# Packing the context rows of a float32 cross-attention kernel into five full products

**Profiler page.** How to read it: one execution, slowest core, us unless ns; L and a number is a source line. 1 busy time by engine, 2 the same in 40 slices (tenths; PEclk the granted TensorE clock), 3 DMA queues, 4 the chain that set the end, 5 groups by cost and what they waited for, 6 DMA issues and landing times. The chain is left out here.

```text
span 1260.6 us, 24405 instructions
## 1 busy us (share of the span) xinstructions
PE 1181.2 (94%) x7917; PEld 1065.2 (85%) x7917; DVE 921.7 (73%) x1652; ACT 832.0 (66%) x1465; POOL 377.4 (30%) x413
## 2 busy tenths in 40 slices
PE   7999999999999999999878999974999999999995
PEld 6989999999999999999766877863889889889885
DVE  1477787877777777777656777763888888888883
ACT  2377778787788787877645445532577777777764
POOL 2000000000000000000011455455176676676675
PEclk9999999999999999999999999976999999999998
DMA  4497999899989876565310111113565566566563
GB/s 172 159 296 227 247 245 249 242 258 237 255 239 251 238 222 190 183 196 176 82 51 1 35 50 46 42 55 113 176 161 154 141 171 161 142 165 171 145 151 36
DMA packets 103989, 205.77 MB, mean 163 GB/s; under 512 B 18665, under 2 KB 45553, under 8 KB 103922
## 3 DMA queue, kind: packets, MB, share of 16 engines
q1 hardware_dynamic: 81010, 166.78, 42.5%
q0 software_dynamic: 22912, 38.17, 15.7%
HBM read 164.93 MB, written 42.12 MB: 164 GB/s over the span
## 5 line engine op out<-in xcount | busy, mean ns | idle before, releaser
L493 DVE TENSOR_TENSOR n_lo<-n_raw,n_hi 112x1024 fp32r<-112x1024 f32 x128 | 156.3, 1221 | 15.0 <-ACT n_hi L368 14.7
L631 PE MATMUL ps_m<-v_hi,w_hi 128*128 128x256 f32 x512 | 150.2, 293 | 4.5 <-DVE w_lo L498 4.5
L498 DVE TENSOR_TENSOR w_lo<-ps_v,w_hi 128x512 fp32r<-128x512 f32 x128 | 87.8, 686 | 89.1 <-ACT w_hi L380 89.1
L1474 POOL DMA_DIRECT2D r_xs<-a_bias_row x40 | 24.5, 612 | 412.2 <-PE ps_s L598 412.2
L631 PE MATMUL ps_m<-v_hi,w_lo 128*128 128x256 f32 x512 | 144.8, 283 | 0.0
L631 PE MATMUL ps_m<-v_lo,w_hi 128*128 128x256 f32 x512 | 144.8, 283 | 0.0
L598 PE MATMUL ps_s<-halves,g_hi 128*128 128x404 f32 x512 | 141.5, 357 | 0.2 <-DVE halves L488 0.2
L1815 POOL DMA_INDIRECT out<-e_y,e_token x64 | 112.7, 1761 | 83.8 <-ACT e_y L1869 66.3
L368 ACT ACTIVATE n_hi<-n_raw 112x1024 fp32r<-112x1024 f32 x128 | 135.0, 1055 | 1.1 <-DMA n_raw<-ctxN 1.1
L488 DVE TENSOR_TENSOR halves<-stage,halves 128x1616 fp32r<-128x1616 f32 x64 | 117.8, 1841 | 14.8 <-ACT halves L361 14.8
L1890 ACT ACTIVATE stage<-e_ps_u,e_gub 128x512 f32<-128x512 f32 (+1 forms) x96 | 59.3, 618 | 103.2 <-PE e_ps_u L2031 58.6
(11 more groups left out here) (282 smaller groups left out, 3360.2 us busy)
## 6 DMA issues: line engine op xcount, KB each, us to landing
stage<-ctxT SPq DMA_DIRECT2D x64, 808.0 KB, 6.6
n_raw<-ctxN SPq DMA_DIRECT2D x64, 448.0 KB, 5.7
n_raw<-ctxN SPq DMA_DIRECT2D x64, 384.0 KB, 6.8
e_gu_raw<-gu SPq DMA_DIRECT2D x48, 512.0 KB, 5.0
r_xs<-a_bias_row POOLq DMA_DIRECT2D x40, 514.0 KB, 4.6
e_dn_raw<-dn SPq DMA_DIRECT2D x24, 512.0 KB, 4.4
e_x_raw<-r_xs SPq DMA_DIRECT2D x16, 514.0 KB, 5.0
rows<-ws_w SPq DMA_DIRECT2D x4, 1024.0 KB, 6.6
```

Source lines behind the costliest of these rows:

```text
L493: dve.tensor_tensor(n_lo[b][:, :, :], n_raw[c % 2][:, :, b, :], n_hi[b][:, :, :].bitcast(F32), ALU.subtract).then_inc(n_lo_done, 1)
L498: dve.tensor_tensor(w_lo[c % 2][:, :, :, b, :].rearrange("p h k q -> p k h q"), ps_v[b][:, :].rearrange("p (k h q) -> p k h q", k=CT, h=2) ...
L631: mm = pe.matmul(ps_m[:, 0:D], x[:, h, k, :, :], y[:, ft, :], start=c == 0 and h == 0 and k == 0 and i == 0, stop=c == CH - 1 and h == 1 a ...
```

**Old kernel.**

| | before |
|---|---|
| median of 3 runs | 1265.15 us (1259.91 to 1267.33) |
| profiled execution, its own time | 1262.29 us |
| its span in the trace | 1260.6 us |
| PE busy | 1181.2 us (94%) |
| DVE busy | 921.7 us (73%) |
| ACT busy | 832.0 us (66%) |
| POOL busy | 377.4 us (30%) |
| DMA, mean over the span | 163 GB/s |

**Task.**

```python
# ctx: 32 batches x 1601 rows x 256; 200 windows of 16 rows, 8 rows apart
seq = jnp.pad(ctx, ((0, 0), (0, conv_seqlen - seqlen), (0, 0)))
windows = seq[:, idx, :]                                   # (32, 200, 16, 256)
summary = windows.reshape(bsz, nwin, dim * SUMMARY_LEN)
summary = jnp.einsum('bnf,mf->bnm', summary, ws_w)
qk = jnp.einsum('bnm,hm->bnh', summary, qa_wk)
qv = jnp.einsum('bnm,hm->bnh', summary, qa_wv)
q_scores = jax.nn.softmax(jnp.einsum('qh,bnh->bqn', qa_q, qk) * scale, axis=-1)
memory = jnp.einsum('bqn,bnh->bqh', q_scores, qv)
h = h + _rmsnorm2d(memory, mn_w)
x = x + _rmsnorm2d(h, hn_w)
x = x + attn(layernorm(x), ...)                            # latent attention
x = x + ffn(layernorm(x), ...)                             # experts
```

**Modification.**

`blocks` takes five matmuls instead of six. The first 128 rows keep their three products. The other 73 rows are laid out by the host as 64 rows and three copies of the last 9 (91 partitions, `ctxR`), and are split so that one tile of operands holds several terms at once:

- one product has the high probabilities of the 64 rows on partitions 0 to 63 and once more on 64 to 127, against a tile with the rows' high halves (a copy, by GpSimd) above their low halves (VectorE);
- the other has the low probabilities of the 64 rows against their high halves, and, on partitions 64 to 90, high, high and low probabilities of the nine rows against their low, high and high halves.

For this VectorE copies parts of the probabilities ahead of the transpose (`copy_rest`, four copies per pair) and makes the mixed tiles after it (three operations of 128 or 64 partitions x 256 in `copy_pt`). Its split of the context rows becomes two operations of 512 columns in place of one of 1024. GpSimd gets two operations per batch and quarter (`pack`: a subtraction of 9 x 512, a copy of 64 x 512), and the clearing of the table is interleaved with them, three pieces per pair. The row buffers are released by the matmuls (`pw_done`) and no longer by the low halves (`n_lo_done`). The host lays both row planes out so that a partition's 2 x 512 numbers are contiguous. Outside of the cross-attention, the gate-and-up weights of the experts' second unit are loaded after that unit's rows, and the scatter of tile 13 is put ahead of the copy of tile 15.

```diff
-NROW = 112
-NREST = 96
-NBLK = NROW + NREST
+FULL, HALF = 128, 64
+REST = NWIN + 1 - FULL - HALF
+COPIES = 3
+PACKED = HALF + COPIES * REST
+NBLK = FULL + HALF + REST
...
+        pt_both, pt_mix = pt_hi[:, 2:4], pt_lo[:, 2:4]
...
             def load_n(t, c):
-                for rows, kt in ((NROW, 0), (NREST, 1)):
-                    sp.dma_start(n_raw[c % 2][0:rows, kt],
-                                 io["ctxN"][bass.ds(2 * t, 2), kt * NROW:kt * NROW + rows, c * CF:(c + 1) * CF]
-                                 .rearrange("b p f -> p b f")).then_inc(n_landed[c % 2], 16)
+                for plane, (rows, name) in enumerate(((FULL, "ctxN"), (PACKED, "ctxR"))):
+                    sp.dma_start(n_raw[c % 2][0:rows, plane], io[name][bass.ds(t, 1), c].rearrange("o p b f -> p (o b) f"))\
+                      .then_inc(n_landed[c % 2], 16)
+
+            def free_n(t, c):
+                sp.wait_ge(pw_done, 2 * CH * t + 2 * (c - 1))
...
-                    sp.wait_ge(n_lo_done, 2 * CH * t + 2 * (c - 1))
+                    free_n(t, c)
...
+            def pack(t, c, b):
+                pool.wait_ge(n_hi_done, 2 * CH * t + (2 * c + b + 1))
+                r = slice(HALF, HALF + REST)
+                pool.tensor_tensor(n_hi[b][r, 1, :], n_raw[c % 2][r, 1, b, :], n_hi[b][r, 1, :].bitcast(F32),
+                                   ALU.subtract).then_inc(packed, 1)
+                pool.tensor_copy(n_lo[b][0:HALF, 1, :], n_hi[b][0:HALF, 1, :]).then_inc(packed, 1)
+
+            def pair(t, clears):
+                for c in range(CH):
+                    for b in range(2):
+                        pack(t, c, b)
+                    if c < clears:
+                        routing.clear(pool, lent, CLEARED * t + (c - CLEARED))
...
             def split_n(t, c, b):
                 dve.wait_ge(n_hi_done, 2 * CH * t + (2 * c + b + 1))
-                dve.tensor_tensor(n_lo[b][:, :, :], n_raw[c % 2][:, :, b, :], n_hi[b][:, :, :].bitcast(F32),
+                dve.tensor_tensor(n_lo[b][:, 0, :], n_raw[c % 2][:, 0, b, :], n_hi[b][:, 0, :].bitcast(F32),
                                   ALU.subtract).then_inc(n_lo_done, 1)
+                dve.tensor_tensor(n_lo[b][HALF:P, 1, :], n_raw[c % 2][0:HALF, 1, b, :],
+                                  n_hi[b][0:HALF, 1, :].bitcast(F32), ALU.subtract).then_inc(half_lo_done, 1)
...
+            def copy_rest(t):
+                dve.wait_ge(exp_done, t + 1)
+                if not (isinstance(t, int) and t == 0):
+                    dve.wait_ge(pt_ready, t)
+                for h in range(2):
+                    at = 1 - h + FULL
+                    dve.tensor_copy(prob_x[:, h, 0:HALF], prob[:, at:at + HALF]).then_inc(prob_copied, 1)
+                    rest = prob[:, at + HALF:at + HALF + REST].rearrange("p (o r) -> p o r", o=1)
+                    dve.tensor_copy(prob_x[:, h, HALF:PACKED].rearrange("p (o r) -> p o r", o=COPIES),
+                                    rest.to_broadcast([P, COPIES, REST])).then_inc(prob_copied, 1)
...
+                dve.wait_ge(pt_lo_done, t + 1)
+                dve.tensor_scalar(pt_mix[:, :, :], pt_mix[:, :, :].bitcast(F32), pick[:, 0:1], None, ALU.mult)\
+                   .then_inc(pt_mixed, 1)
+                dve.wait_ge(pt_mixed, 3 * t + 1)
+                dve.scalar_tensor_tensor(pt_mix[:, :, :], pt_both[:, :, :].bitcast(F32), pick[:, 1:2],
+                                         pt_mix[:, :, :].bitcast(F32), ALU.mult, ALU.add).then_inc(pt_mixed, 1)
+                dve.wait_ge(pt_mixed, 3 * t + 2)
+                dve.tensor_copy(pt_both[HALF:P, :, :], pt_both[0:HALF, :, :]).then_inc(pt_mixed, 1)
...
                     else:
                         copy_w(t, c, 0)
                         if not last:
+                            copy_rest(t + 1)
                             split_n(t + 1, 0, 0)
                             copy_pt(t + 1)
...
-                i = 0
-                for kt in range(2):
-                    for x, y in hi_lo_products(pt_hi, pt_lo, n_hi[b], n_lo[b]):
-                        mm = pe.matmul(ps_w[b][:, :], x[:, kt, b, :, :], y[:, kt, :], start=i == 0, stop=i == 5)
-                        i += 1
+                for i, (x, y) in enumerate(hi_lo_products(pt_hi, pt_lo, n_hi[b], n_lo[b])):
+                    pe.matmul(ps_w[b][:, :], x[:, b, :], y[:, 0, :], start=i == 0, stop=False)
+                pe.wait_ge(half_lo_done, 2 * CH * t + (2 * c + b + 1))
+                pe.wait_ge(packed, 2 * (2 * CH * t + (2 * c + b + 1)))
+                if b == 0 and c == 0:
+                    pe.wait_ge(pt_mixed, 3 * t + 3)
+                pe.matmul(ps_w[b][:, :], pt_both[:, b, :], n_lo[b][:, 1, :], start=False, stop=False)
+                mm = pe.matmul(ps_w[b][:, :], pt_mix[:, b, :], n_hi[b][:, 1, :], start=False, stop=True)
                 mm.then_inc(pw_done, 1)
...
             def transpose_prob(t):
                 pe.wait_ge(exp_done, t + 1)
+                pe.wait_ge(prob_copied, 4 * t + 4)
...
-                for kt in range(2):
-                    for h in range(2):
-
-                        mm = pe.transpose(ps_p[0:NROW, :].rearrange("p (k b h q) -> p k b h q", k=2, b=2, h=2)
-                                          [:, kt, :, h, :],
-                                          prob[:, 1 - h + kt * NROW:1 - h + (kt + 1) * NROW], ident[:, :])
+                planes = ps_p[:, :].rearrange("p (k h q) -> p k h q", k=4, h=2)
+                for h in range(2):
+                    pe.transpose(planes[:, 0:2, h, :], prob[:, 1 - h:1 - h + FULL], ident[:, :])
+                    mm = pe.transpose(planes[:, 2:4, h, :], prob_x[:, h, :], ident[:, :])
                 mm.then_inc(pt_ready, 1)
...
+                if n == NTILE + 2:
+                    routing.scatter(pool, n - 5)
                 if 3 <= n < NTILE + 3:
                     keep(n - 3)
-                if n >= 5:
+                if n >= 5 and n != NTILE + 2:
                     routing.scatter(pool, n - 5)
...
+    n = ctx.reshape(PAIRS, 2, NT, CH, CF).transpose(0, 3, 2, 1, 4)
+    rest = [n[:, :, FULL:FULL + HALF]] + COPIES * [n[:, :, FULL + HALF:NBLK]]
```

More of the change, by code:

```diff
@@ L186, in cross_attention @@
         t_lo = [halves[:, 2 + i] for i in range(2)]
-        n_raw = [sb(f"n_raw{i}", [NROW, 2, 2, CF]) for i in range(2)]
-        n_hi = [sb(f"n_hi{i}", [NROW, 2, CF], F32R) for i in range(2)]
-        n_lo = [sb(f"n_lo{i}", [NROW, 2, CF], F32R) for i in range(2)]
+        n_raw = [sb(f"n_raw{i}", [P, 2, 2, CF]) for i in range(2)]
+        n_hi = [sb(f"n_hi{i}", [P, 2, CF], F32R) for i in range(2)]
+        n_lo = [sb(f"n_lo{i}", [P, 2, CF], F32R) for i in range(2)]
         attention_weights.place_staged_bias(n_raw[0][:, :, :, :].rearrange("p k b f -> p (k b f)"))
@@ L196, in cross_attention @@
         w_lo = [sb(f"w_lo{i}", [P, 2, CT, 2, S], F32R) for i in range(2)]
-        pt_hi = sb("pt_hi", [NROW, 2, 2, 2, S], F32R)
-        pt_lo = sb("pt_lo", [NROW, 2, 2, 2, S], F32R)
+        pt_hi = sb("pt_hi", [P, 4, P], F32R)
+        pt_lo = sb("pt_lo", [P, 4, P], F32R)
+        pt_both, pt_mix = pt_hi[:, 2:4], pt_lo[:, 2:4]
+        pick = sb("pick", [P, 2])
+        prob_x = sb("prob_x", [P, 2, P])
         pw = [sb(f"pw{i}", [P, CF]) for i in range(2)]
-        prob = sb("prob", [P, 1 + 2 * NROW])
+        prob = sb("prob", [P, 2 + NWIN])
         other = sb("other", [P, NWIN])
@@ L205, in cross_attention @@
         den = sb("den", [P, 1])
-        a1 = sb("a1", [P, DK, S])
+        a1, qa_q = [x[:, 0:DK * S].rearrange("p (k q) -> p k q", k=DK) for x in (score, other)]
         rden = sb("rden", [P, PAIRS])
         ws = rows[:, :, :].rearrange("p (s m x) d -> p s m (x d)", s=2, m=DK)
-        qa_q = sb("qa_q_sb", [P, DK, S])
         qa_wk, qa_wv = [x[:, :].rearrange("p (k d) -> p k d", k=DK) for x in pw]
@@ L250, in cross_attention @@
         pt_hi_done = sem("pt_hi_done")
+        pt_mixed = sem("pt_mixed")
+        prob_copied = sem("prob_copied")
+        half_lo_done = sem("half_lo_done")
+        packed = sem("packed")
         pt_lo_done = sem("pt_lo_done")
@@ L291, in _ @@
                 if c >= 2:
-                    sp.wait_ge(n_lo_done, 2 * (c - 1))
+                    free_n(0, c)
                 load_n(0, c)
@@ L301, in _ @@
                     load_t(t + 1, c)
-                    sp.wait_ge(n_lo_done, 2 * CH * t + 2 * (c - 1))
+                    free_n(t, c)
                     load_n(t, c)
             for c in range(CH):
-                sp.wait_ge(n_lo_done, 2 * CH * (PAIRS - 1) + 2 * (c - 1))
+                free_n(PAIRS - 1, c)
                 load_n(PAIRS - 1, c)
@@ L314, in _ @@
         def _(pool):
-            tiles = [n_raw[0][NREST:NROW, 1, :, :], n_raw[1][NREST:NROW, 1, :, :], prob[:, :], ident[:, :]]
+            tiles = [n_raw[0][HALF:P, 1, :, :], n_raw[1][HALF:P, 1, :, :], prob_x[:, :, :], prob[:, :], ident[:, :]]
             for i, tile in enumerate(tiles):
@@ L321, in _ @@
```

(60 more changed lines are left out.)

**Estimate beforehand.** TensorE, busy 100 of 100 us, was taken to bound the cross-attention. 29.4 - 20 + 3 - 1 gave 11 us, 9 taken from the median: 1256 us, between 1240 and 1271.

**After the run.** Change in run time: +7.1%.

| | before | after |
|---|---|---|
| median | 1266.18 us (1259.91 to 1267.33, 4 runs; the fourth was timed beside after) | 1355.71 us (1351.46 to 1361.12, 4 runs) |
| ratio to before | | 1.0715, 95% interval 1.0685 to 1.0746 |
| profiled execution | 1262.29 us | 1361.12 us |
| first transpose of the probabilities | 68.7 us | 70.7 us |
| a pair, mean of 15 (first to last of those transposes) | 35.66 us | 41.25 us |

The account below looks back on a forecast made before the run.

Parts of the forecast that it names:

- One matmul of six goes: Cross-attention, TensorE: one of six ps_w matmuls of 0.23 us goes; 128 fewer are 29.4 us, 1.84 us per pair.
- 1.35 us per pair are given back at its end: End of each pair: stall and later low half return some 1.35 of 1.84 us at 15 ends, 20 us in all.
- TensorE's one named wait, ahead of each pair's transposes: Pair's end: TensorE arrives about 0.46 us earlier, the chain doesn't, and four copies come first: about 1.0 us of stall.
- The four small copies: Pair's end, before the transposes of the probabilities: DVE makes four small copies first, estimated at 0.5 us.
- the start cost 2 (forecast 1): Before the first pair of the cross-attention: one more stall, costing 1 us.
- A few more waits: Cross-attention: POOL's work rises to about half, block products wait for it, buffers release later; 9 us taken instead of 11.
- The strongest way to the other side: Block groups: POOL's two operations or later loads late in most quarters, 0.3 us in each of 128, 38 us, giving 1285 us.
- The row buffers are released 2 us later: Cross-attention loads: row buffers released some 2 us later while DMA is 0.92 busy, a reason for a few more waits.
- The scatter of tile 13 put into an idle time of 3.83 us: Before the last copy, POOL idle 3.83 us: scattering tile 13 there brings the experts' start forward by about 3 us.

**Why the prediction was wrong.**

The main cause of the measured 7% is GpSimd's subtraction of nine rows, 512 columns wide, 128 times. With that one operation cut to 8 columns from the second pair on, the kernel took 1257.65 us instead of 1355.71; with GpSimd's copy cut as well, 1255.77 us, 0.5% faster than before. The subtraction reads SBUF while VectorE subtracts two SBUF tiles, and the two engines then run by turns. That these turns make the larger part of the loss was shown by a run that had GpSimd's full work on tiles which TensorE never waits for: 1315.75 us, some 60 of the 100 us by plain times.

- *One matmul of six goes, 29.4 us or 1.84 us per pair.* Right as far as the rows go: TensorE was the bound, and its matmuls are still 0.23 us apart in after. No run took this term by itself.
- *1.35 us per pair are given back at its end, so 0.49 are left.* Right, once the blocking is away: with GpSimd's two operations cut to 8 columns a pair took 35.21 us instead of 35.66, a gain of 0.45, so 1.39 of the 1.84 were given back. Of these, 0.76 us are TensorE's one named wait, ahead of each pair's transposes, forecast at about 1.0; the rest has no wait of TensorE to its name. The four small copies took 0.46 us in all, estimated at 0.5. That this kernel took 1255.8 us, as the forecast's 1256 had it, is partly luck: it was 7 us below its own before, where the forecast took off 9. Against the profiled run of before its fifteen pairs gained 7 us and the part behind the cross-attention 3, while the start cost 2 (forecast 1) and the last pair 1.
- *A few more waits, since POOL goes from 7% to half and each block product waits for it.* This is the step that failed. POOL did go to 55%, but it was weighed only as a wait of TensorE for POOL's results, and priced, with the later release of the buffers, at 2 us; that it would stretch VectorE's operations stood at nothing. The nine-row subtraction cost about 98 us (1355.71 against 1257.65), and what it took first of all was VectorE's time. A pair has 27.5 us of busy VectorE before (0.77 of 35.66) and 30.0 with the added operations but a short GpSimd (0.85 of 35.21); with the whole change it is 39.5 (0.958 of 41.25), more than the 35.2 us which a pair takes without them. The 9.5 us of difference are VectorE's operations stretched by the turns: the 128 x 512 subtraction has a median of 1.51 us instead of 0.69, a TENSOR_SCALAR of 128 x 256 has 1.21 instead of 0.35.
- *The strongest way to the other side: POOL's operations late in most quarters, 38 us more, 1285 us.* The sum is off: 38 on top of 1256 are 1294. The right engine, but another mechanism, and 70 us short of what was measured. TensorE waited for VectorE's low half of `w` (35 us of the 540 between 100 and 640 us) and for the mixed probabilities (16 us); no wait for POOL stands in that list. Only when VectorE's second subtraction was cut to 8 columns did one appear, for GpSimd's copy, 8 us from 200 to 600 us.
- *The row buffers are released 2 us later, with DMA 0.92 busy.* No loss from it was seen: with all of that in place and GpSimd's operations short, the DMA share is 0.77 and TensorE stands for no load.
- *The scatter of tile 13 put into an idle time of 3.83 us brings 3 us.* Nearly right in sum (2.1 us), for another reason. POOL issued the last scatter 24.4 us after the copy of tile 14 before and 22.9 after; VectorE's indices became the next wait, as the rows below show. From that scatter to the first product of the experts it was 12.3 us and is 9.7, with the second unit's weights loaded later. The first products came 229.9 us after the end of the cross-attention and come after 227.8; of these 2.1 us, 0.8 are left at the end of the span (616.9 and 616.1 us).

The timeline of POOL in after, from the last scatter of tile 13 over the copy of tile 15 to the next scatter; the idle time has moved behind the copy:

```profile
948.49 0.97 POOL L1551 DMA_INDIRECT r_xs<-r_xf,r_index  x1 [0.30 <-issue]
949.47 0.40 POOL L1042 COPY r_xf<-a_xf 128x256 f32<-128x256 f32 x1
952.51 0.98 POOL L1551 DMA_INDIRECT r_xs<-r_xf,r_index  x1 [2.64 <-DVE r_index L1247]
```

How full VectorE is, and which of the stretched operations TensorE waits for, both enter into what the turns cost. The kernel before, with the same GpSimd work set aside and waited for by nobody, had VectorE at 89% instead of 77%, and TensorE still at 100; its time was 1270.4 us beside 1263.1. The change first raised VectorE's own work and then laid the turns on top. But room on VectorE alone is not enough: with its second subtractions (64 x 512) in the kernel after cut to 8 columns it was busy 87%, less than those 89, and TensorE still fell to 92.

On where these turns come from, the Trainium skill ("SBUF — State Buffer", section "Who interferes with whom") says that GpSimd's ports to SBUF are VectorE's second pair, an exclusive lock: a VectorE operation with two SBUF inputs contends with a GpSimd instruction that reads SBUF, not with one that only writes. The runs agree: the two-SBUF subtraction is stretched (a maximum of 1.78 for 0.68 us), the one with a PSUM input is not (0.66 to 0.69), and beside GpSimd's memsets the 112 x 1024 subtraction of the kernel before stays at 1.21 to 1.23 us. The same section says that a VectorE operation with one SBUF input in a two-port mode contends as well; the TENSOR_SCALAR from 0.35 to 1.21 us fits that.

What stays open: with GpSimd's full work added beside the path, in the kernel after, somewhat over half of the loss came (1315.75 us, 1.037 of before; GpSimd had two short operations more in that run, so this is an estimate). The rest appears when its results are the ones waited for. With each of VectorE's second subtractions (64 x 512) cut to 8 columns, about half of the loss stayed (1310.03 us, 1.033), with waits for the mixed probabilities and for GpSimd's copy. That these are turns which now lie on TensorE's own path is argued from the waits, not separated by a run. A part of the rest may be TensorE's clock, which averaged 0.98 of full speed from 100 to 640 us in after and 1.00 from 200 to 600 us in those two runs; 11 us is the most that it can have cost there, by an estimate from the 2% of 540 us. In the last pair, which took 14 us more, TensorE's granted clock was also lower: 0.77 from 700 to 745 us, against 0.96 in the matching stretch of before and 1.00 with the short GpSimd operations; it follows stretches in which TensorE stood, and its share of the 14 us was not measured.

**What to carry to other kernels.**

Before work that reads SBUF is given to an idle GpSimd, count VectorE's operations that take two SBUF inputs in the same stretch: here the two ran by turns, so VectorE's work and these turns together have to fit under the bound. That they fit is needed but not enough: with VectorE at 87% and TensorE waiting for the stretched operations, 3.3% were still lost. Nine partitions cost GpSimd hardly less per column than 128 (1.29 us for 9 x 512 are 2.5 ns per column, 0.74 us for another two-input operation of 128 x 256 are 2.9), so a subtraction of nine rows may be dearer than the matmuls it saves. VectorE's operation that reads PSUM and GpSimd's memsets did not collide here.

**What was not expected of the hardware.**

- A subtraction of 9 x 512 on GpSimd takes 1.26 to 1.29 us at the least, and at 8 columns a mean of 0.54; one of a single number had a median of 1.14 us beside a busy VectorE and 0.19 when free. Even this smallest read waited for its turn.
- VectorE is stretched too, not only GpSimd: a 0.68 us operation that starts during GpSimd's subtraction took up to 1.78 us. Its long 1.84 us operation was hardly ever stretched (median 1.84), since in this order it was GpSimd that met it while it ran.
- Adding 12 points to VectorE's share, up to 89%, cost nothing in a stretch bound by TensorE when nobody waited for GpSimd's work; in the whole change, at 96%, a pair took 16% longer, and 7% longer with VectorE back at 87% but GpSimd's results waited for.
